# All expert slots between attention iterations 12 and 13, with a token table in place of adding scatters

**Trace summary.** The page is one execution under the profiler, slowest core; times in us unless marked ns, Lnnn a source line. Parts: engine busy times, 40 slices in busy tenths (PEclk is TensorE's granted clock), DMA queues, the critical chain, the costliest instruction groups (busy, mean ns, idle before and its releaser), DMA issues.

```text
span 202.4 us, 6864 instructions
## 1 busy us (share of the span) xinstructions
PE 189.6 (94%) x2329; PEld 151.3 (75%) x2329; DVE 133.7 (66%) x469; ACT 133.2 (66%) x320; POOL 121.9 (60%) x155
## 2 busy tenths in 40 slices
PE   6899999969999999999999989999999999999970
PEld 6476766545566666666666758999999999999970
DVE  5889996645798877777777887455555455455540
ACT  3278879685767777777777864756556556556530
POOL 4748740111157766666665103788888888888885
PEclk9999999996999999999999999999999999999998
DMA  4730499999922222222228492699999999997231
GB/s 128 234 101 14 111 225 186 128 272 291 262 58 68 69 69 68 69 70 67 69 69 240 147 254 89 154 247 189 206 211 197 215 192 214 214 215 151 25 29 11
DMA packets 32608, 29.49 MB, mean 146 GB/s; under 512 B 6048, under 2 KB 24896, under 8 KB 32576
## 3 DMA queue, kind: packets, MB, share of 16 engines
q1 hardware_dynamic: 25792, 24.82, 47.0%
q0 software_dynamic: 6784, 4.24, 16.7%
HBM read 20.10 MB, written 11.56 MB: 156 GB/s over the span
## 4 chain that ended last, share of the span: by engine, by line
PE 85%; DVE 4%; ACT 3%; issue 3%; POOL 3%; DMA 2%; DVEq 0%; POOLq 0%
PE feat L708 16%; PE feat L586 9%; PE o_bank L720 8%; PE feat L720 8%; PE o_bank L629 7%; PE kv_bank L603 7%; PE feat L568 7%; PE o_bank L641 4%; PE kv_bank L613 3%; PE feat L498 3%; PE feat L499 3%; POOL out L467 2%; PE feat L515 2%; DMA out<-k_all,slots_all 2%; PE o_bank L509 1%
## 5 line engine op out<-in xcount | busy, mean ns | idle before, releaser
L467 POOL DMA_INDIRECT out<-k_all,slots_all x39 | 60.9, 1561 | 13.3 <-DVE k_all L1153 10.2
L872 ACT ACTIVATE q_all<-feat,w_slot 128x128 f32<-128x128 f32 x156 | 44.5, 369 | 30.2 <-PE feat L708 30.2
L708 PE MATMUL feat<-v_all,w_slot 128*128 128x128 f32 x312 | 41.3, 275 | 0.8 <-ACT v_all L877 0.8
L437 POOL DMA_INDIRECT sorted_x<-rows_all,place_i x32 | 31.6, 987 | 15.8 <-PE feat L586 6.8
L708 PEld LDWEIGHTS feat<-v_all,w_slot 128*128 128x128 f32 x312 | 38.0, 192 | 1.1 <-issue 1.1
L432 POOL TENSOR_SCALAR o_bias<-kv_sum,den_eps 128x1 f32<-128x1 f32 x32 | 9.2, 287 | 31.5 <-DVE kv_T L1088 22.8
L720 PE MATMUL o_bank<-w_sb,q_all 128*128 x160 | 21.2, 276 | 0.1
L1145 DVE SCALAR_TENSOR_TENSOR gated_b<-b_all,slots_all,out_row 128x128 f32<-128x128 f32 x39 | 13.8, 353 | 10.1 <-issue 10.1
L816 ACT ACTIVATE k_feat<-feat 128x512 f32<-128x512 f32 x16 | 9.6, 597 | 16.1 <-PE feat L568 16.1
L720 PE MATMUL feat<-w_sb,q_all 128*128 x152 | 20.1, 275 | 0.0
L603 PE MATMUL kv_bank<-k_feat,v_all 128*32 128x129 f32 x512 | 17.8, 274 | 2.2 <-issue 2.2
(11 more groups left out here) (151 smaller groups left out, 314.8 us busy)
## 6 DMA issues: line engine op xcount, KB each, us to landing
w_slot<-w1x SPq DMA_DIRECT2D x39, 258.0 KB
sorted_x<-ones_f SPq DMA_DIRECT2D x1, 2535.0 KB, 20.5
w1x<-in_w SPq DMA_DIRECT2D x1, 2048.0 KB, 26.3
out<-res SPq DMA_DIRECT2D x16, 128.0 KB
x_all<-in_x SPq DMA_DIRECT2D x7, 256.0 KB, 4.2
slots_all<-sorted_x SPq DMA_DIRECT2D x23, 65.0 KB, 3.5
out<-k_all,slots_all POOLq DMA_INDIRECT x39, 4.7
slots_all<-sorted_x SPq DMA_DIRECT2D x1, 520.0 KB, 4.5
```

Source lines behind the costliest of these rows:

```text
L437: pool.indirect_dma_start(sorted_x, bass.IndirectOffsetOnAxis(ap=place_i[:, t:t + 1], axis=0), rows_all[:, t, :], None).then_inc(x_moved, 16)
L467: pool.indirect_dma_start(out_rows, bass.IndirectOffsetOnAxis(ap=slot_rows[j % SLOT_RING][:, D + 1:XW].bitcast(I32), axis=0), y_sb[j % Y_R ...
L708: ins = pe.matmul(bank[:, a * P:(a + 1) * P], w1_slot[j % W1_RING][:, a * P:(a + 1) * P], xsT[j % X_RING][:, :], start=True, stop=True)
L872: act.activation(hidden_T[j % H_RING][:, a * P:(a + 1) * P], hid_bank[j % HID][:, a * P:(a + 1) * P], ACT.Gelu, bias=w1_slot[j % W1_RING][ ...
```

**Old kernel.**

- time, median of 3 runs: 203.16 us (203.03 to 204.92)
- span of the profiled execution: 202.4 us; its own time is not recorded, the median stands for it
- TensorE (PE) busy: 189.6 us, 94%
- VectorE (DVE) / ScalarE (ACT) / GpSimd (POOL) busy: 66% / 66% / 60%
- granted TensorE clock, mean: 0.988 of full speed
- DMA moved: 29.49 MB, of them 4.24 MB by GpSimd's queue
- 39 adding scatters on GpSimd: 60.9 us busy, 1561 ns each
- 32 row moves on GpSimd: 31.6 us busy, 987 ns each

**Task.**

```python
xn = _layernorm(x, axis=-1)                      # x: 16 batches x 256 rows x 128
qp = relu(einsum('bhsd,hdf->bhsf', q, rw)) + EPS # q, k, v = heads of xn @ W + b
kp = relu(einsum('bhsd,hdf->bhsf', k, rw)) + EPS
kv = einsum('bhsf,bhsd->bhfd', kp, v)
out = einsum('bhsf,bhfd->bhsd', qp, kv) / (einsum('bhsf,bhf->bhs', qp, kp.sum(axis=2))[..., None] + EPS)
attn = out @ Wo + bo
...
gate = top_p[:, 0] / (top_p[:, 0] + top_p[:, 1]) # of softmax(xn @ wr + br)
for e in range(8):                               # w1[e]: 128x512, w2[e]: 512x128
    hout = gelu(xn @ w1[e] + b1[e]) @ w2[e] + b2[e]
    ffn = ffn + where(top1 == e, hout * gate, 0)
return x + attn + ffn
```

**Change tried.** All 39 expert slots run in one block after attention iteration 12 (`SPLIT = 13`); iterations 13 to 15 and the attention tail follow. All 32 moves are issued by iteration 12, four an iteration. `put` scatters plainly to a DRAM table with one row per token and 4 x 128 pad rows; a put waits for the one four before it. After the last put the table is read back densely into the space of w2, and VectorE or GpSimd adds it to `x_all`, which also holds x plus attention; `x_all` is stored. w1 is loaded from the input, b1 is read from its transposed tile, and the copy `w1x` is gone. `out_bias` moves from GpSimd to VectorE.

```diff
+SPLIT = 13
-KF_MOVES = {i: 1 for i in range(FIRST_MOVES + 1, 15)}
-QF_MOVES = {i: 2 for i in range(FIRST_MOVES, 15)}
+KF_MOVES = {i: 2 for i in range(FIRST_MOVES + 1, SPLIT)}
+QF_MOVES = {i: 2 for i in range(FIRST_MOVES, SPLIT - 1)}
-ACT_TURNED = 2
+ACT_TURNED = 1
+YT_LOADS = [(10, 12), (0, 2), (12, 16), (8, 10), (2, 8)]
+POOL_PAIRS = [0, 1, 2, 3]
...
+        token_y = nc.dram_tensor("token_y", [ROWS + PADS * P, D], F32, kind="Internal").ap()
...
+        y_tok = w2_sb[:, :].rearrange("p (b n) -> p b n", b=NBATCH)
...
-            sp.dma_start(w1x[:, 0:I], w1.rearrange("e p n -> (e p) n")).then_inc(w1x_in, 16)
+            sp.wait_ge(kf_ps, W2_AT)
             sp.dma_start(w2_sb[:, :].rearrange("p (e a d) -> p e a d", e=E, a=IB),
                          w2.rearrange("e (a p) d -> p e a d", p=P)).then_inc(w2_in, 16)
...
-                sp.dma_start(w1_slot[j % W1_RING][:, :], w1x[bass.ds(e * P, P), :]).then_inc(w1_in[j % W1_RING], 16)
+                sp.dma_start(w1_slot[j % W1_RING][:, :], w1_rows[bass.ds(e * P, P), :]).then_inc(w1_in[j % W1_RING], 16)
...
             sp.wait_ge(x_moved, 16 * TILES)
-            load_x_part(0)
-            load_x_part(1)
-            store_res(NBATCH - 6)
-            store_res(NBATCH - 5)
-            load_x_part(2)
+            for n in range(len(PARTS)):
+                load_x_part(n)
...
+            for j in range(SLOTS - Y_RING, SLOTS):
+                sp.wait_ge(y_out[j % Y_RING], 16 * (j // Y_RING + 1))
+            for n, (lo, hi) in enumerate(YT_LOADS):
+                sp.dma_start(y_tok[:, lo:hi, :], token_y_b[lo:hi].rearrange("b p n -> p b n")).then_inc(yt_in[n], 16)
+            store_summed(10)
+            sp.wait_ge(pool_added, 1)
+            store(0, 2)
...
+            store_summed(14)
+            store_summed(15)
+            sp.wait_ge(out_stored, 16 * stores[0])
...
             def put(j):
                 pool.wait_ge(y_ready, j + 1)
-                pool.indirect_dma_start(out_rows, bass.IndirectOffsetOnAxis(ap=slot_rows[j % SLOT_RING][:, D + 1:XW].bitcast(I32), axis=0),
-                                        y_sb[j % Y_RING], None, bounds_check=last_row, oob_is_err=False,
-                                        compute_op=ALU.add) \
-                    .then_inc(y_out[j % Y_RING], 16)
+                if j >= PADS:
+                    pool.wait_ge(y_out[(j - PADS) % Y_RING], 16 * ((j - PADS) // Y_RING + 1))
+                pool.indirect_dma_start(token_y, bass.IndirectOffsetOnAxis(ap=slot_rows[j % SLOT_RING][:, D + 1:XW].bitcast(I32), axis=0),
+                                        y_sb[j % Y_RING], None).then_inc(y_out[j % Y_RING], 16)
...
+            for n in POOL_PAIRS:
+                pool.wait_ge(r_ready, 2 * n + 2)
+                yt_loaded(pool, 2 * n)
+                pool.tensor_tensor(x_all[:, 2 * n:2 * n + 2, :], x_all[:, 2 * n:2 * n + 2, :], y_tok[:, 2 * n:2 * n + 2, :],
+                                   ALU.add).then_inc(pool_added, 1)
...
                 if i == NBATCH - 1:
                     outputs(i - 2)
+                if i == SPLIT - 1:
+                    turn_slot(0)
                 if i >= 1:
                     key_values(i)
...
+            for i in range(SPLIT):
+                attention(i)
             pe.wait_ge(placed, 3)
             pe.wait_ge(w2_in, 16)
+            up(0)
+            turn_slot(1)
+            turn_slot(2)
+            up(1)
+            read_expert(0)
+            turn_slot(3)
+            for j in range(2, SLOTS):
                 up(j)
                 read_expert(j - 1)
                 if j + 2 < SLOTS:
                     turn_slot(j + 2)
                 down(j - 2)
...
             down(SLOTS - 1)
+            for i in range(SPLIT, NBATCH):
+                attention(i)
+            q_features(15)
+            turn(16)
+            out_project(11)
+            out_project(12)
+            outputs(14)
+            outputs(15)
+            out_project(13)
+            out_project(14)
+            out_project(15)
...
-                                   bias=w1_slot[j % W1_RING][:, I + a:I + a + 1]).then_inc(hid_ready, 1)
+                                   bias=b1_T[:, bass.ds(e * IB + a, 1)]).then_inc(hid_ready, 1)
...
+            def add_y(n):
+                if 2 * n + 2 <= 10:
+                    dve.wait_ge(r_ready, 2 * n + 2)
+                yt_loaded(dve, 2 * n)
+                adds[0] += 1
+                dve.tensor_tensor(x_all[:, 2 * n:2 * n + 2, :], x_all[:, 2 * n:2 * n + 2, :], y_tok[:, 2 * n:2 * n + 2, :],
+                                  ALU.add).then_inc(y_added, 1)
...
-                dve.tensor_tensor(res[b % R_RING][:, :].rearrange("p (k d) -> p k d", k=K), bank.rearrange("p (k d) -> p k d", k=K),
+                dve.tensor_tensor(x_all[:, b, :].rearrange("p (k d) -> p k d", k=K), bank.rearrange("p (k d) -> p k d", k=K),
                                   x_all[:, b, :].rearrange("p (k d) -> p k d", k=K), ALU.add).then_inc(r_ready, 1)
...
```

More of the change, by code:

```diff
@@ L40 @@
 AHEAD = 16
+PADS = 4
+FILLS = -(-SLOTS // PADS)
 PARTS = [(0, 2), (2, 8), (8, AHEAD)]
 FIRST_MOVES = 4
-KF_MOVES = {i: 1 for i in range(FIRST_MOVES + 1, 15)}
-QF_MOVES = {i: 2 for i in range(FIRST_MOVES, 15)}
+SPLIT = 13
+KF_MOVES = {i: 2 for i in range(FIRST_MOVES + 1, SPLIT)}
+QF_MOVES = {i: 2 for i in range(FIRST_MOVES, SPLIT - 1)}
+W2_AT = 5
 SLOT_RING = AHEAD
 Y_RING = 16
-R_RING = 4
 W1_RING = 6
 X_RING = 4
-ACT_TURNED = 2
+ACT_TURNED = 1
 H_RING = 4
@@ L58 @@
 EARLY = 4
-WX = I + IB
+YT_LOADS = [(10, 12), (0, 2), (12, 16), (8, 10), (2, 8)]
+POOL_PAIRS = [0, 1, 2, 3]
 LN_EPS = 1e-5
@@ L75, in strided @@
             return bass.AP(ap.tensor, ap.offset, [list(ap.ap[0])] + [list(d) for d in dims])
-        sorted_x = nc.dram_tensor("sorted_x", [SLOTS * P, XW], F32, kind="Internal").ap()
-        w1x = nc.dram_tensor("w1x", [E * P, WX], F32, kind="Internal").ap()
+        sorted_x = nc.dram_tensor("sorted_x", [FILLS * PADS * P, XW], F32, kind="Internal").ap()
+        token_y = nc.dram_tensor("token_y", [ROWS + PADS * P, D], F32, kind="Internal").ap()
         ident = sb("ident", [P, P], F32)
@@ L82, in build @@
         ones_b = sb("ones_b", [P, P], BF16)
-        ones_f = sb("ones_f", [P, XW], F32)
+        ones_f = sb("ones_f", [P, PADS, XW], F32)
         wq_sb = sb("wq_sb", [P, D], F32)
@@ L162, in build @@
         gate_s = sb("gate_s", [P, TILES], F32)
-        res = [sb(f"res{u}", [P, K * D], F32) for u in range(R_RING)]
         gated_b2 = [sb(f"gated_b2{n}", [P, D], F32) for n in range(2)]
         slot_rows = [slots_all[:, u, :] for u in range(SLOT_RING)]
-        w1_slot = [sb(f"w1_slot{u}", [P, WX], F32) for u in range(W1_RING)]
+        w1_slot = [sb(f"w1_slot{u}", [P, I], F32) for u in range(W1_RING)]
+        y_tok = w2_sb[:, :].rearrange("p (b n) -> p b n", b=NBATCH)
         v_flat = v_all[:, :, :].rearrange("p t n -> p (t n)")
@@ L207, in build @@
         br_in, bias_in, b2_in = sem("br_in"), sem("bias_in"), sem("b2_in")
-        b1_loaded, b1_ready, w1x_in = sem("b1_loaded"), sem("b1_ready"), sem("w1x_in")
+        b1_loaded, b1_ready = sem("b1_loaded"), sem("b1_ready")
         w2_in, filled = sem("w2_in"), sem("filled")
@@ L224, in build @@
         pk_turned, inv_ready, tok_scaled, tok_ready = sem("pk_turned"), sem("inv_ready"), sem("tok_scaled"), sem("tok_ready")
-        r_ready, r_stored = sem("r_ready"), [sem(f"r_stored{u}") for u in range(R_RING)]
+        r_ready, out_stored = sem("r_ready"), sem("out_stored")
+        yt_in = [sem(f"yt_in{n}") for n in range(len(YT_LOADS))]
+        y_added, pool_added = sem("y_added"), sem("pool_added")
         slot_in = [sem(f"slot_in{u}") for u in range(SLOT_RING)]
@@ L232, in build @@
         y_ps, y_ready = sem("y_ps"), sem("y_ready")
-        primed = sem("primed")
         y_out = [sem(f"y_out{u}") for u in range(Y_RING)]
@@ L237, in build @@
         out_b = out.rearrange("b (p k) d -> b p (k d)", k=K)
-        out_rows = out.rearrange("b s d -> (b s) d")
+        token_y_b = token_y[0:ROWS, :].rearrange("(b p k) d -> b p (k d)", p=P, k=K)
         def due(eng, s, n):
@@ L282, in rows_in, with yt_loaded @@
                 eng.wait_ge(slot_in[j % SLOT_RING], 16 * (j // SLOT_RING))
+        def yt_loaded(eng, b):
+            for n, (lo, hi) in enumerate(YT_LOADS):
+                if lo <= b < hi:
+                    eng.wait_ge(yt_in[n], 16)
         block = ctx.enter_context(nc.Block(no_gpsimd_drain=True))
@@ L320, in _ @@
             sp.wait_ge(ones_made, 1)
-            sp.dma_start(sorted_x.rearrange("(j p) w -> p j w", p=P),
-                         strided(ones_f[:, :], [(0, SLOTS), (1, XW)])).then_inc(filled, 16)
-            sp.dma_start(w1x[:, 0:I], w1.rearrange("e p n -> (e p) n")).then_inc(w1x_in, 16)
+            for n in range(PADS):
+                sp.dma_start(sorted_x.rearrange("(j c p) w -> p j c w", c=PADS, p=P)[:, :, n, :],
```

(174 more changed lines are left out.)

4 lines of the change are left out of this document (removed).

**After the run.** The kernel now needs 2.1% more time.

The changed kernel takes 206.82 us (median of 4, 206.17 to 208.52), the kernel before beside it 203.09 us (202.74 to 204.92). The ratio is 1.0214 with a 95% interval of 1.0168 to 1.0260: slower, and the interval leaves open whether by more than 2%. On a second chip, in the experiments, it was 206.69 us against 203.91 us, ratio 1.0121 (1.0067 to 1.0174). The ratios are taken over fast executions and are not the quotients of these medians. Single executions of the kernel before spread over 200.8 to 205.8 us on that second chip, those of the changed kernel over 205.6 to 207.2 us.

What follows compares the result with a forecast made beforehand. TensorE was taken to bound the kernel: 98.75 + 3.6 + 1.5 + 73.9 (39 slots) + 24.2 + 3.2 = 205.2 us of span, plus 0.8 us, forecast as 205.9 us, 1.4% slower, with a range of 202 to 209.5 us.

Steps and rivals of the forecast that it cites:

- TensorE bounds the middle, and a slot costs 1.896 us: Whole kernel: TensorE, share 94%, runs without gaps where the change touches it; 39 expert slots at 1.896 us make 73.9 us.
- The slots can start where key_values(12) ran, at 97.86 us: Hand-over after iteration 12: expert slots take the place of its key_values, at 97.86 us in the trace of before.
- the w1 copy goes, but nothing waited for it: Early traffic: the w1 copy in DRAM and its traffic are removed, with no gain counted because nothing waited for them.
- A wait of about 3.6 us for slot 0: Hand-over: TensorE stands still about 3.6 us until 101.5, for the last two row moves, their landing and the first load.
- 1.5 us for the pipeline's start and the clock: After the wait for slot 0: starting the slot pipeline, and perhaps a lower clock, cost another 1.5 us.
- The attention block at the end is 1 us shorter without slots in its waits, 24.2 us to the last projection: Attention tail after the slots: 25.2 us before, about 1 us shorter with no slots to fill its waits, so 24.2 us.
- Residual, store and landing, 3.2 us: End of the kernel: last residual 0.5 us, then a plain store bounded by the 2.7 us of a like load.
- 0.8 us between span and time: Added to the summed span of 205.2 us to get the kernel's time: 0.8 us.
- The other side that I named, 200.8 us: Hand-over: rows land in time, restart is free, 3.6 and 1.5 us vanish; faster by over 1% was given 17%.

**Why the kernel became slower, and which steps of the prediction held.**

The main cause is the hand-over from attention to the expert slots: TensorE waited 3.2 us there and lost 2.7 us more in starting again. GpSimd needs 1.26 us for each of the 32 row moves, issues them back to back from 53.4 to 93.7 us, and the last must land (1.4 us) and be loaded (2.2 us) before slot 0 can be turned, while TensorE is ready at 94.1 us. It stood 3.2 us and then worked at half clock. With only 28 of the 32 moves made, wait and half clock were both gone, the span fell from 204.4 to 200.1 us, and the kernel took 201.9 us instead of 206.8. That is no shown gain over the kernel before, whose 15 executions on the same chip were four of 200.5 to 202.0 us and eleven of 204.1 to 206.3 us. The second cause is the attention block at the end, 3.5 us longer than its share without slot work was before (26.9 against 23.4 us); the adds of the token table make 2.0 us of that. Against both stand 3.7 us at the end of the span, where the adding scatters ran late before, and 3.7 us of an early pause that the one trace of the kernel before had and the trace of the changed kernel had not.

- *TensorE bounds the middle, and a slot costs 1.896 us.* Right: it still does (0.89 + 0.89 + 0.11 us a slot).
- *The slots can start where key_values(12) ran, at 97.86 us.* This step missed: it was 94.12. The profiled execution of the kernel before held a 2.2 us pause of TensorE at 43.7 us and a stretch at half clock behind it. I took that stretch as given. With the w1 copy removed and the w2 load held back in the kernel before, the profiled execution had no pause and iteration 12 started 3.25 us earlier. With the same traffic put back in the changed kernel the profiled execution had no pause either. So what makes it stays open, and so does whether "the w1 copy goes, but nothing waited for it" was wrong: it was read from the waits with a named releaser, and this pause has none. Nor is it shown that the change removed the pause; the kernel before may have executions without it.
- *A wait of about 3.6 us for slot 0.* Right in size (3.20 and 3.83 us in two executions), wrong in one link, so the size is in part luck. I let the last two moves wait for iteration 12's key features. They didn't: GpSimd was issuing without a break, so it is the moves' own rate, from the first at 53.4 us on, that sets the date. Landing was 1.4 us (estimate 1.5), the load 2.2 (2.7).
- *1.5 us for the pipeline's start and the clock.* Undersized: 2.7 us. With four moves fewer, at full clock, 1.1 us remain for the start, so the clock took about 1.6 us (an estimate from the two traces).
- *The attention block at the end is 1 us shorter without slots in its waits, 24.2 us to the last projection.* This step missed: it took 26.9 us. I charged the adds nothing in the sum and named 1 to 2 us for them only beside it. With all adds left out it was 24.9 us (175.07 to 199.96), and the kernel fell from 206.7 to 204.7 us. So the adds cost 2.0 us, and the block without them is 0.3 us shorter than the 25.2 us of before, not 1. VectorE's own four adds are 0.67 us each when nothing holds them up; GpSimd's hold up a VectorE product beside them.
- *Residual, store and landing, 3.2 us.* Oversized: 2.6 us. The end of before, 6.3 us from the last matmul to the end because the adding scatters ran every 1.87 us and late, is indeed gone.
- *0.8 us between span and time.* Undersized: executions that show both have 1.8 us for the changed kernel and 1.8 to 2.3 us, median 2.1, for the kernel before. I had set one execution's span beside another's time.

The sum came out near the measured 206.8 us by luck. The start, the wait and the end (3.7 + 0.4 + 0.6 us too much) balanced the restart, the attention block and the span (1.2 + 2.7 + 1.0 us too little). The other side that I named, 200.8 us if the rows came in time and the restart cost nothing, is close to the 201.9 us of the run with four moves fewer, though its terms carry the same misses.

**What to carry to other kernels.**

When a block of work is moved forward on the engine that bounds the kernel, count back from its first input: number of transfers times the issue period of the engine that issues them, plus one landing and one load. If that ends after the new place, the engine stands still, and pays again at the lower clock; starting one iteration later, or having less to issue ahead of it, may then be worth more than a smooth middle (the later start was not run). And before a trace's stretch is carried over as fixed, look in it for pauses without a releaser: here, of two traces with the same early traffic, one had such a pause and one had not. Where single executions of a kernel differ by 3.6 us, one trace tells of one of them only.

**What the runs showed of the hardware.**

GpSimd's adds and VectorE's product of two SBUF operands did not merely slow each other. Taking the three GpSimd adds of a group as equal (3.93 us, 1.31 each), the VectorE product ended 0.17 to 0.18 us after the end of one of them in three traces: 190.62 against 190.45 us in the changed kernel, whose two rows are

```profile
187.83 3.93 POOL L491 TENSOR_TENSOR x_all<-x_all,w_sb 128x512 f32<-128x512 f32 x3 [4.34 <-DMA w_sb<-token_y]
...
189.95 0.67 DVE L1117 TENSOR_TENSOR attn_tok<-pk_tok,inv_den 128x256 f32<-128x256 f32 x1
```

191.50 against 191.32 us in its repetition, and 192.08 against 191.90 us without VectorE's adds. Its length, 0.67, 0.95 or 1.25 us, only tells when it began, and GpSimd's adds took 3.93 us each time. A VectorE add was held up as well: in the repetition of the changed kernel it took 1.45 us instead of 0.67 (184.85 to 186.30) beside GpSimd's first add (184.48 to 185.76). The Trainium skill states it so, in "SBUF — State Buffer", section "Who interferes with whom": the pair of ports that VectorE and GpSimd share is an exclusive lock, and VectorE operations with two SBUF inputs contend for it with a GpSimd operation that reads SBUF. The traces agree, though both VectorE operations end sooner after GpSimd's than their own length, so the first part of them is not shown to be blocked.

In the changed kernel TensorE's clock was still full during the pause of 3.2 us and fell to half only once work had resumed, for about 3 us. That is not so each time: with the early traffic put back, TensorE stood from 94.0 to 97.8 us and the granted clock was 0.50 from 96 to 98 us, before work had resumed. The Trainium skill, "TensorE: Matmul & The Clock Gate", says in "What's actually happening" that the throttled clock is the default and activity releases it; the stretches at 0.54 and 0.61 behind the first pause, and at 0.50 in the second, agree.

A plain scatter of 128 rows occupied GpSimd for 0.96 us and came every 1.26 us; the accumulating one with a bounds check 1.56 us, every 1.87 us, and the last of them ended the kernel before. What the accumulation and what the bounds check adds was not told apart.
